# Flamingo block on one core: the last expert layer transposed, the attention before it reordered

## The edit

In the attention, TensorE's list is put in another order, and two steps move to a later iteration: the transposes of the probabilities serve the tile of the iteration before, and the output projection the one two before. The lists of ScalarE and VectorE follow. The four additions of gathered rows become three, of which the first adds two pairs at once. The addition of the output bias moves from GpSimd to VectorE, and the copy of the row numbers goes ahead of the weighing. The pipeline has one more iteration to run in and out.

```diff
-        PE = Steps(m.sem("c_pe"), ["s", "pv0", "pv1", "v0", "v1", "x", "y", "q0", "k0", "q1", "k1",
-                                   "pt0", "pt1"], -2)
-        SC = Steps(m.sem("c_act"), ["copy", "pv0", "pv1", "v0", "exp0", "exp1", "v1", "x", "y", "k0", "k1",
-                                    "pt0", "pt1"], -2)
-        VE = Steps(m.sem("c_dve"), ["add0", "add1", "norm", "max0", "max1", "sub0", "sub1", "mixed", "stats", "sum0",
-                                    "go", "aggr", "sum1", "recip", "scale0", "scale1", "q0", "q1", "y1"], -2)
-        PO = Steps(m.sem("c_pool"), ["weigh", "mix0", "mix1", "mix2", "mix3", "r1", "r2", "y2"], -2)
+        PE = Steps(m.sem("c_pe"), ["pt0", "pt1", "v0", "s", "v1", "x", "pv0", "pv1", "y", "q0", "k0", "q1", "k1"], -2)
+        SC = Steps(m.sem("c_act"), ["pt0", "pt1", "copy", "x", "v0", "v1", "exp0", "exp1", "pv0", "pv1", "y", "k0",
+                                    "k1"], -2)
+        VE = Steps(m.sem("c_dve"), ["norm", "add0", "add1", "max0", "max1", "sub0", "sub1", "mixed", "stats", "sum0",
+                                    "go", "aggr", "sum1", "recip", "scale0", "scale1", "q0", "q1", "y1", "y2"], -2)
+        PO = Steps(m.sem("c_pool"), ["weigh", "mix0", "mix1", "mix2", "r1", "r2"], -2)
         gathered = m.sem("c_gathered")
         rows_u = m.sb("c_out_rows", [P, TOP0], mybir.dt.uint32)
         rows_copied, rows_seen = m.sem("c_rows_copied"), m.sem("c_rows_seen")
         pe_free, pool_free = m.sem("c_pe_free"), m.sem("c_pool_free")
-        RING = PE.names[1:]
+        RING = [n for n in PE.names if n != "s"]
...
+            elif n[0] == "y":
+                tile = it - 2
             else:
-                tile = it - 1 if n[0] == "y" or n[:2] == "pv" else it
...
 
                     def pv():
-                        pe.wait_ge(SC.sem, SC.at("pt1", it - 1))
+                        pe.wait_ge(SC.sem, SC.at("pt1", it))
                         pe.sem_inc(pe_free, 1)
...
-                        pe.wait_ge(SC.sem, SC.at("pv1", it))
+                        pe.wait_ge(SC.sem, SC.at("pv1", it - 1))
                         for k in range(CH):
...
-                        pe.wait_ge(VE.sem, VE.at(f"scale{h2}", it))
+                        pe.wait_ge(VE.sem, VE.at(f"scale{h2}", it - 1))
                         for j in range(4):
...
                         if n == "x":
+                            act.wait_ge(PE.sem, PE.at("v1", it))
                             ins = act.activation(inT[:, :, :].rearrange("p a b -> p (a b)"), slot(n)[:, 0:2 * P],
                                                  ACT.Copy)
                         elif n == "y":
                             act.wait_ge(VE.sem, VE.at("y1", it - 1))
                             ins = act.activation(y_raw[:, :], slot(n)[:, 0:D], ACT.Copy)
                         elif n[0] == "v":
+                            act.wait_ge(PE.sem, PE.at("pv1", it))
                             ins = act.activation(v[:, int(n[1]), :], slot(n), ACT.Copy)
                         elif n[0] == "k":
                             for j in range(4):
...
                         elif n[:2] == "pv":
                             k = 4 * int(n[2])
+                            act.wait_ge(PE.sem, PE.at("y", it))
                             ins = act.activation(oT[:, k:k + 4, :].rearrange("p c s -> p (c s)"), slot(n), ACT.Copy)
                         else:
...
                         elif n == "y1":
                             dve.wait_ge(SC.sem, SC.at("y", it))
-                            xt = g["x"][:, it - 1, :]
+                            xt = g["x"][:, it - 2, :]
                             dve.scalar_tensor_tensor(xt, y_raw[:, :], g["tanh_g"][:, 1:2], xt, ALU.mult,
                                                      ALU.add).then_inc(VE.sem, 1)
+                        elif n == "y2":
+                            xt = g["x"][:, it - 2, :]
+                            dve.wait_ge(VE.sem, VE.at("y1", it))
+                            dve.tensor_tensor(xt, xt, g["out_bias1"][:, :], ALU.add).then_inc(VE.sem, 1)
                         else:
                             h2 = int(n[-1])
                             p8 = probs[:, 4 * h2:4 * h2 + 4, :, :].rearrange("p c b j -> p (c b) j")
                             m8 = slice(8 * h2, 8 * h2 + 8)
                             if n[:3] == "add":
                                 dve.wait_ge(PE.sem, PE.at("s", it))
-                                dve.wait_ge(PE.sem, PE.at("pt1", it - 1))
+                                dve.wait_ge(PE.sem, PE.at("pt1", it))
                                 dve.tensor_tensor(probs[:, :, h2, :], scores[:, h2, :].rearrange("p (c j) -> p c j", j=S),
...
             def _(pool):
+                def copy_rows(it):
+                    pool.tensor_copy(rows_u[:, :], g["out_rows"][:, it + 3, :]).then_inc(rows_copied, 1)
+
...
                                 weighed[:, :, :], fetched[:, :, :],
                                 g["gates"][:, it + 2, :].unsqueeze(2).broadcast_to([P, TOP0, D]), ALU.mult)
-                        elif n[:3] == "mix":
+                        elif n == "mix0":
+                            pool.wait_ge(PO.sem, PO.at("weigh", it))
+                            ins = pool.tensor_tensor(weighed[:, 0:2, :], weighed[:, 0:2, :], weighed[:, 2:4, :],
+                                                     ALU.add)
+                        elif n == "mix1":
+                            pool.wait_ge(PO.sem, PO.at("mix0", it))
+                            ins = pool.tensor_tensor(weighed[:, 0, :], weighed[:, 0, :], weighed[:, 1, :], ALU.add)
+                        elif n == "mix2":
                             xt = g["x"][:, it + 2, :]
-                            pool.wait_ge(PO.sem, PO.at(PO.names[PO.names.index(n) - 1], it))
-                            pool.sem_inc(pool_free, 1)
-                            ins = pool.tensor_tensor(xt, xt, weighed[:, int(n[3]), :], ALU.add)
-                        elif n == "y2":
-                            xt = g["x"][:, it - 1, :]
-                            pool.wait_ge(VE.sem, VE.at("y1", it))
-                            pool.sem_inc(pool_free, 1)
-                            ins = pool.tensor_tensor(xt, xt, g["out_bias1"][:, :], ALU.add)
+                            pool.wait_ge(PO.sem, PO.at("mix1", it))
+                            ins = pool.tensor_tensor(xt, xt, weighed[:, 0, :], ALU.add)
                         elif n == "r1":
                             pool.wait_ge(VE.sem, VE.at("aggr", it))
```

```diff
+        T = 4
+        NG = TILES // T
+        NB = E1 // 2 + 1
+        SH = NB - 1
+        xT = m.sb("d_xT", [P, NG, T * P])
+        xT_in = m.sb("d_xT_in", [P, T * P])
...
+        w3 = m.sb("d_w3", [P, T, 3, E1], BF16)
+        w3T = m.sb("d_w3T", [3 * E1, NG, T * P], BF16)
+        wb = m.sb("d_wb", [P, 2, BANK])
+        h = m.sb("d_h", [P, 3, BANK])
+        yT = m.sb("d_yT", [P, T * P])
+        select = m.sb("d_select", [3 * E1, E1 * I1], BF16)
+        w_bank = m.psum("d_w_bank", [P, BANK])
+        y_bank = m.psum("d_y_bank", [P, BANK])
+        back_bank = m.psum("d_back_bank", [P, BANK])
...
+        PE = Steps(m.sem("d_pe"), blocks(lambda b: [f"gu{b}"] + ([f"wb{b}"] if b < SH else []) + [f"d{(b - 2) % NB}"]
+                                         + {3: ["back"], 4: ["x"], 6: ["logits"], 15: ["wt"]}.get(b, [])))
+        SC = Steps(m.sem("d_act"), blocks(lambda b: [f"th{b}"] + ([f"wb{b}"] if b < SH else [])
+                                          + {1: ["ev"], 4: ["xin", "x"], 6: ["logits"], 15: ["wt"]}.get(b, [])))
+        ROUTE = {0: ["stats"], 1: ["go", "aggr"], 3: ["norm"], 4: ["y"], 7: ["sc", "choice"], 8: ["go_top", "top"],
+                 9: ["gs", "gt", "eq", "eqtri"], 10: ["beat", "rank", "gm", "masked"], 11: ["go_top8", "top8"],
+                 12: ["go_left", "left", "picked"], 13: ["w", "wsum", "wsum_eps", "wrec", "wts"],
+                 14: ["w1", "rest1", "w2", "rest2", "w3"]}
+        VE = Steps(m.sem("d_dve"), blocks(lambda b: [f"a{b}", f"b{b}"] + ROUTE.get(b, [])))
+        PO = Steps(m.sem("d_pool"), ["r1", "r2"] + [f"c{b}" for b in range(SH)])
+        LATE = (f"d{NB - 2}", f"d{NB - 1}", "ev", "back", "y")
+        EARLY = ["x", "xin", "logits", "wt", "r1", "r2"] + [n for b in ROUTE for n in ROUTE[b] if n != "y"]
...
+        def over_groups(eng, body, ahead_of_first=None):
             body(-1)
+            if ahead_of_first is not None:
+                ahead_of_first()
             body(0)
+            with eng.Fori(1, NG - 1) as it:
                 body(it)
+            body(NG - 1)
+            body(NG)
...
+                    def gate_up(b):
+                        if b == 0:
+                            pe.wait_ge(SC.sem, SC.at("x", it - 1))
+                        pe.wait_ge(VE.sem, VE.at(f"b{b - 2}", it) if b >= 2 else VE.at(f"b{SH - b}", it - 1))
```

(202 more changed lines are left out.)

241 lines of the change are left out of this document (80 added, 161 removed).

## The computation

```python
# step 3: attention of the normed x over ctx
q = jnp.einsum('bnd,hde->bhne', query, Wq) + bq[None, :, None, :]
k = jnp.einsum('bmd,hde->bhme', key, Wk) + bk[None, :, None, :]
v = jnp.einsum('bmd,hde->bhme', value, Wv) + bv[None, :, None, :]
q = q / jnp.sqrt(jnp.asarray(q.shape[-1], q.dtype))
logits = jnp.einsum('bhne,bhme->bhnm', q, k)
logits = logits + -10000000000.0 * (1.0 - mask)
attn = jax.nn.softmax(logits, axis=-1)
ctx = jnp.einsum('bhnm,bhme->bhne', attn, v)
ctx = jnp.transpose(ctx, (0, 2, 3, 1)).reshape(ctx.shape[0], ctx.shape[2], -1)
return jnp.dot(ctx, Wo) + bo

# step 4: mixture of experts on the normed x
topk_idx, topk_w = _gate(x, gate_w, gate_bias)
g = jnp.einsum('th,eih->eti', x, expert_gate)
u = jnp.einsum('th,eih->eti', x, expert_up)
outs = jnp.einsum('eti,ehi->eth', jax.nn.silu(g) * u, expert_down)
outs_t = jnp.transpose(outs, (1, 0, 2))
gathered = jnp.take_along_axis(outs_t, topk_idx[:, :, None], axis=1)
final = (gathered * topk_w[:, :, None]).sum(1)
shared = _mlp(residuals, shared_gate, shared_up, shared_down)
return final.reshape(orig_shape) + shared
```

## Where the time went without the edit

| | before |
|---|---|
| median of 3 runs | 1684.62 us |
| profiled execution's own time | 1691.42 us |
| span of its profile | 1689.8 us |
| TensorE matmul busy | 1518.2 us (90%) |
| VectorE busy | 1224.9 us (72%) |
| ScalarE busy | 891.4 us (53%) |
| GpSimd busy | 745.5 us (44%) |
| mean granted TensorE clock | 0.97 |

### Profiler output for the unedited kernel

One profiled execution on the slowest core, in us unless ns is written; L12 is line 12 of the kernel. 1 busy time (PEld: TensorE's weight loads), 2 busy tenths in 40 slices (PEclk: granted clock), 3 DMA queues, 4 the chain that ended last, 5 costly groups with the idle time before them and its releaser, 6 DMA issues. The chain is left out here.

```text
span 1689.8 us, 52525 instructions
## 1 busy us (share of the span) xinstructions
PE 1518.2 (90%) x16560; PEld 1205.5 (71%) x16561; DVE 1224.9 (72%) x3313; ACT 891.4 (53%) x2023; POOL 745.5 (44%) x1064
## 2 busy tenths in 40 slices
PE   2999999999999972999388988888979999999999
PEld 2788787887887862999267777777746666676766
DVE  5788888888888853762177777777747777777776
ACT  1676767667667740555155556555533333333333
POOL 4134344344344342222577777776413333333333
PEclk9999999999999975999699999999979999999999
DMA  8600000000000044665100000000000000000000
GB/s 218 169 14 16 16 12 17 14 12 19 12 14 17 12 119 139 189 189 168 38 20 23 20 22 22 20 23 19 14 1 5 5 5 5 6 5 5 5 5 7
DMA packets 83902, 69.28 MB, mean 41 GB/s; under 512 B 17506, under 2 KB 73170, under 8 KB 83730
## 3 DMA queue, kind: packets, MB, share of 16 engines
q1 hardware_dynamic: 66178, 36.54, 7.9%
q0 software_dynamic: 12416, 30.17, 5.7%
q10 hardware_dynamic: 5264, 2.01, 0.4%
HBM read 41.41 MB, written 27.26 MB: 41 GB/s over the span
## 5 line engine op out<-in xcount | busy, mean ns | idle before, releaser
L1604 ACT ACTIVATE d_th<-d_g_bank 128x512 f32<-128x512 f32 (+1 forms) x160 | 85.6, 535 | 240.1 <-PE d_u_bank L1543 107.9
L1753 POOL TENSOR_TENSOR d_h<-d_a,d_wts 128x512 f32<-128x512 f32 x128 | 134.5, 1051 | 100.8 <-DVE d_a L1645 47.4
L1417 POOL DMA_INDIRECT c_fetched<-expert_outputs,c_out_rows x128 | 135.2, 1056 | 61.3 <-issue 32.3
L456 POOL DMA_INDIRECT expert_tokens<-r_kept,r_rows x128 | 130.8, 1022 | 54.2 <-issue 45.5
L1571 PE MATMUL d_y_bank<-wT,d_hT 128*128 128x128 f32 x1088 | 148.4, 278 | 0.0
L1571 PEld LDWEIGHTS d_y_bank<-wT,d_hT 128*128 128x128 f32 x1088 | 133.9, 192 | 12.6 <-issue 8.9
L1635 DVE SCALAR_TENSOR_TENSOR d_a<-d_th,d_g_bank 128x512 f32<-128x512 f32 (+1 forms) x160 | 97.1, 607 | 55.7 <-ACT d_th L1604 26.7
L1540 PE MATMUL d_g_bank<-wT,d_xfT 128*128 128x512 f32 x256 | 133.1, 602 | 1.8 <-ACTq L68 0.9
L1543 PE MATMUL d_u_bank<-wT,d_xfT 128*128 128x512 f32 x256 | 131.6, 596 | 0.0
L670 PE MATMUL a_ring<-b_values,a_kvT 128*128 128x512 f32 x256 | 127.4, 607 | 0.8 <-PEq L68 0.6
L850 POOL TENSOR_TENSOR a_tmp<-a_mv,eps 128x1 f32<-128x1 f32 x32 | 14.3, 448 | 250.4 <-DVE a_mv L827 244.4
(11 more groups left out here) (235 smaller groups left out, 3963.9 us busy)
## 6 DMA issues: line engine op xcount, KB each, us to landing
b_rows<-expert_tokens SPq DMA_DIRECT2D x192, 64.0 KB, 1.9
expert_outputs<-b_y POOLq DMA_DIRECT2D x48, 256.0 KB, 2.9
b_values<-in_L_ffn_values_dram SPq DMA_DIRECT2D x8, 512.0 KB, 6.1
ctx_sb<-in_ctx_dram SPq DMA_DIRECT2D x4, 512.0 KB, 7.8
x_sb<-in_x_dram SPq DMA_DIRECT2D x4, 512.0 KB, 7.7
expert_tokens<-r_kept,r_rows POOLq DMA_INDIRECT x128
c_fetched<-expert_outputs,c_out_rows POOLq DMA_INDIRECT x128, 2.6
out_dram<-x_sb SPq DMA_DIRECT2D x32, 64.0 KB, 1.5
```

The source lines that it names most:

```text
L456: pool.indirect_dma_start(g["xs"], bass.IndirectOffsetOnAxis(self.rows[:, j:j + 1], 0), self.kept[:, :], None, bounds_check=E0 * REGION - ...
L1417: pool.indirect_dma_start(fetched[:, j, :], None, g["ys"], bass.IndirectOffsetOnAxis(rows_u[:, j:j + 1], 0), bounds_check=SLOTS0 * P - 1). ...
L1604: ins = act.activation(th[:, q % 2, 0:WIDTH[q]], g_bank[:, q % 2, 0:WIDTH[q]], ACT.Tanh, scale=0.5)
L1753: pool.tensor_tensor(h[:, q % 2, :].rearrange("p (e i) -> p e i", e=8), a[:, q % 2, :].rearrange("p (e i) -> p e i", e=8), wts[:, 8 * q:8 ...
```

## Forecast, written ahead of the run

Both stages were taken as limited by TensorE or a loop through it. Expert layer 29 us less, with 8 and 3 given back, net 18, plus attention 38, made 56: from 1684.6 to 1629 us, range 1604 to 1656.

## On the chip

The kernel needs nearly the same time, 0.46% more.

The changed kernel takes 1695.67 us (median of 5 runs, 1695.09 to 1697.52), the kernel before, beside it, 1687.42 us. The ratio is 1.0046, 95% interval 1.0025 to 1.0067: it is 0.46% (8 us) slower, where 56 us less were forecast. The profiled span is 1693.6 us against 1689.8.

A forecast was written before the change was run, and what follows sets the result against it.

The forecast's parts named there:

- so they should keep up: Expert layer, one block: 2.8 us on TensorE against 1.4 for VectorE's two passes and 1.05 for GpSimd's one.
- the sum of its matmuls, 49.1 us: Expert layer, group of four tiles: wide f32 matmuls 43.9 us, bf16 spreading 3.5, transposes and routing some 1.7.
- 29 us less had been forecast: Expert layer on TensorE: 393 us for 8 groups instead of 422 us for 32 tiles, before start and tail.
- 8 were forecast: Expert layer's start: routing of four tiles before the first matmul gives back about 8 us.
- 3 were forecast: Expert layer's end: a tail with one more copy, transposes back and a larger store gives back about 3 us.
- 38 were forecast: Attention: reordering TensorE's list takes a tile from 12.5 to 11.3 us, 38 us less over 32 tiles.
- the spreading matmul in bf16: Expert layer: 16 such matmuls a group, estimated at a quarter of the f32 turn, 0.22 us each, 3.5 together.
- the forecast's worst case of 1749 us: Expert layer's bf16 matmul takes the f32 turn, adding 82 us, and attention only breaks even; slower had chance 0.07.
- Both forecast sums: Expert layer's TensorE time: 13.2 us for one tile before, 49.1 us for a group of four after.

## Afterwards

### Why the prediction was wrong

**The main cause.** The kernel came out 0.46% slower, not 56 us faster, because TensorE stands still three times at each seam between two groups of four tiles in the new expert layer, and in six of seven cases runs at half clock after the longest of these waits. A group takes 57.9 us. With the three seam waits taken away, and the matrix work and layout left as they were, a group took 50.0 us and the kernel 1645.2 us beside 1694.9 for the kernel before (ratio 0.9700, against 1.0046 with the waits): 3.5% of the time. In the traces the expert layer shrank from 456.4 to 402.8 us by it.

**The step that failed.** The prediction said that a block of the group has 2.8 us on TensorE where VectorE takes 1.4 and GpSimd 1.05, "so they should keep up", and so put a group at the sum of its matmuls, 49.1 us, with nothing for waits. That compares throughput within a group, and there it holds: between the seams blocks follow each other every 2.80 us, although GpSimd took 1.28. It leaves out the order of the lists across the seam, three times:
- GpSimd's list puts the next group's two normalization steps ahead of the group's first product. They wait for VectorE's statistics, which come behind the second block, and the product starts 4.7 us after its operands are there. TensorE waits 2.56 us for it a group, 18.1 us in all. With these two steps moved behind the second product, and nothing else, the kernel took 1667.3 us (ratio 0.9832 to before) and its expert layer 31 us less.
- 17 is odd. With two banks in turn, the last block of a group and the first of the next share a bank, and TensorE waits 1.36 to 1.97 us a group until VectorE has read it, 11.9 us in all. With the bank numbers running on over the seam the kernel took 1688.0 us (ratio 0.9954) and its expert layer 10 us less.
- The transposes of the routing weights wait 1.52 us a group for the last part of VectorE's split into three bf16 parts, 10.2 us in all. This one was not taken away alone; with all three away the layer took 54 us less, 13 more than with the first two apart.

**The clock was left out.** In the changed kernel the granted clock falls to 0.83 over the 10 us around a seam, and f32 matmuls of 0.86 us from start to start take 1.7 us: half of 2.4 GHz, so 1.2. Ahead of it TensorE had stood 1.7 us for the bank and, some 7 us later, 2.56 us for GpSimd. It fell so after six of the seven waits for GpSimd; after the one left, of 2.57 us like the others, it stayed at 1.00, and why is open. With GpSimd's wait gone the clock stayed at 1.00 through all groups, although the two other waits were still there; with the bank's wait gone it fell as before. So the 18.1 us of waits for GpSimd cost some 31, 1.7 times their length. The Trainium skill, "TensorE: Matmul & The Clock Gate", Part 1, says that the array's clock is gated to half while the engine has been idle and is released by activity. The two levels are those of these traces.

**The rest of the gap, from the two traces.** From the first gate matmul to the end of the last down matmul the expert layer went from 436.0 us (1251.08 to 1687.12) to 456.4 (1228.37 to 1684.74), where 29 us less had been forecast: 49 us off. Its start, from the attention's last matmul to the first gate matmul, went from 8.2 us (1242.93 to 1251.08) to 23.3 (1205.06 to 1228.37): 15 us given back where 8 were forecast, since TensorE has the whole routing of four tiles ahead of it. In this stretch it waits 12.07 us in one piece, while VectorE goes through its routing steps down to the split of the weights (1215.44 to 1227.11):

```profile
1227.16 0.66 PE L1621 MATMUL d_in_bank<-d_ident,d_w 128*96 128x128 bf16 x4 [12.07 <-DVEq L68]
```

Its end, from the last down matmul to the end of the span, went from 2.7 to 8.9 us: 6 us where 3 were forecast. The attention, from its first scores to its last matmul, went from 403.2 to 370.6 us, 33 less where 38 were forecast. These four differences, 49, 7, 3 and 5 us, add up to the 64 us between 56 faster and 8 slower. No run changed the start or the end.

**What was right.** That the attention would gain about what was forecast, 38 us, and how: with its half of the change alone the kernel was 38.2 us faster (1656.66 beside 1694.87). A tile went from 12.5 to 11.3 us, as forecast, because VectorE no longer waited for the scores. That the total agrees to the microsecond is luck, though: some 4 us went back in the longer run-out, which the forecast left out, the traces show 30 to 33 us, and the median of the kernel before moved by up to 10 us from one set of runs to the next (1684.62, 1687.42, 1694.87). It was also right that the spreading matmul in bf16 takes a quarter of the f32 turn (0.22 us beside 0.86); the forecast's worst case of 1749 us, in which it takes a full one, did not come. And it was right that dropping the transposes pays: four tiles took 53.8 us before (13.45 each) and 50.0 without the seam waits. Both forecast sums were a little low (13.2 a tile, 49.1 a group), and their difference held. Start and end included, the expert layer without seam waits is 12 us shorter than the old one (0.9700 against 0.9773).

**The range.** The forecast range of 1604 to 1656 us had no room for this, and the chance of slower was put at 0.07. The one way to slower that was priced was a rate; the one that came was a wait, of which the order of the lists in the diff was the only sign.

### What to carry to other kernels

When a loop body is made longer by grouping, the sum by engine says what a group could cost; what it does cost is also set at the seam. Go through each engine's list from the last steps of one turn to the first of the next, and ask of the first steps what stands ahead of them in the same queue and whether buffers that alternate within a turn still alternate over its end (an odd number of blocks on two banks does not). Price a wait of TensorE at more than its length where the clock may fall behind it: here 18 us of waits cost some 31.

### What the runs showed of the hardware that was not expected

GpSimd's product of two full f32 tiles of 128 x 512 took 1277 ns; the one of the kernel before, with one operand broadcast over 64 elements, took 1051 ns. No run tested the broadcast alone.

Some small steps of VectorE that start while GpSimd is at its product last until it ends. The same cast of 128 x 128 took 0.23 us at 1226.29, with GpSimd idle, and 1.18 us here, ending at 1337.82 beside GpSimd's 1337.72. Others keep their time: MATCH_REPLACE8 took 0.18 us at 1330.16 and a TENSOR_REDUCE 0.29 us at 1332.98, both beside a product.

```profile
1226.29 0.23 DVE L1798 CAST d_w<-d_wrest 128x128 bf16<-128x128 f32 x1
```

```profile
1336.37 1.35 POOL L1837 TENSOR_TENSOR d_h<-d_a,d_wb 128x512 f32<-128x512 f32 x1 [2.12 <-DVE d_w L1794]
...
1336.64 1.18 DVE L1798 CAST d_w<-d_wrest 128x128 bf16<-128x128 f32 x1
```

The Trainium skill, "SBUF — State Buffer", section "SBUF: two separate sides", says that VectorE, in a mode with two ports or with two inputs in SBUF, and GpSimd share a port pair as an exclusive lock that is held for a whole instruction; the row agrees. By this one cast the split of the weights ends about 1 us later than its parts add up to, just ahead of the transposes that wait 1.52 us for it.
